# A fused mixer and feed-forward layer on eight cores: another order of the first scan and retrieval, and of one product of up

**Profiler page.** The page is one execution under the profiler, slowest core; times in us unless marked ns, Lnnn a source line. Parts: engine busy times, 40 slices in busy tenths (PEclk is TensorE's granted clock), DMA queues, the critical chain, the costliest instruction groups (busy, mean ns, idle before and its releaser), DMA issues.

```text
span 592.7 us, 8410 instructions; the slowest of 8 cores (589.9 to 592.7 us)
## 1 busy us (share of the span) xinstructions
PE 575.0 (97%) x2778; PEld 262.6 (44%) x2778; DVE 302.3 (51%) x452; ACT 181.6 (31%) x249; POOL 259.5 (44%) x421
## 2 busy tenths in 40 slices
PE   8989999999999999999999998999999999999994
PEld 3444444444444444444444443444444444444442
DVE  3886723364533331121332356988989887323222
ACT  3766841133313341222223223333333333001011
POOL 2677761166403341000012269999899990001010
PEclk9999999999999999999999999999999999999998
DMA  7973039464526466900105740554445500010101
GB/s 212 338 152 54 6 53 156 79 107 72 92 51 106 72 93 111 149 4 2 72 35 109 132 115 36 97 110 78 73 74 103 108 2 1 1 71 36 71 36 72
DMA packets 14202, 49.51 MB, mean 84 GB/s; under 512 B 1744, under 2 KB 3152, under 8 KB 13392
## 3 DMA queue, kind: packets, MB, share of 16 engines
q0 software_dynamic: 8544, 31.46, 32.4%
q1 hardware_dynamic: 5328, 17.45, 8.4%
q10 hardware_dynamic: 288, 0.07, 0.1%
HBM read 72.04 MB, written 8.39 MB: 136 GB/s over the span
## 4 chain that ended last, share of the span: by engine, by line
PE 85%; DMA 4%; issue 3%; DVE 3%; POOL 3%; ACT 1%; DVEq 0%; POOLq 0%; ACTq 0%; SPq 0%
PE pb L462 13%; PE pa L462 13%; PE pc L632 10%; PE pa L632 10%; PE pb L632 7%; PE pc L725 7%; PE pa L725 7%; PE pb L725 6%; PE pc L338 5%; DMA x<-xin 4%; PE psc L725 3%; PE pc L278 1%; PE pt L413 1%; POOL r L248 1%; PE pb L338 1%
## 5 line engine op out<-in xcount | busy, mean ns | idle before, releaser
L243 POOL TENSOR_SCALAR r<-mv 128x1 f32<-128x1 f32 x32 | 6.2, 193 | 187.7 <-DVE mv L645 169.0
L462 PE MATMUL pa<-x2t,wgu 128*128 128x512 f16 x384 | 87.6, 379 | 0.6 <-ACT sil L470 0.6
L462 PE MATMUL pb<-x2t,wgu 128*128 128x512 f16 x384 | 87.8, 379 | 0.0
L632 PE MATMUL pa<-wd,h 128*128 128x512 f16 x276 | 61.5, 379 | 0.0
L632 PE MATMUL pc<-wd,h 128*128 128x512 f16 x276 | 61.5, 379 | 0.0
L462 PEld LDWEIGHTS pa<-x2t,wgu 128*128 128x128 f16 x384 | 37.0, 98 | 44.5 <-issue 1.5
L462 PEld LDWEIGHTS pb<-x2t,wgu 128*128 128x128 f16 x384 | 37.1, 98 | 42.8
L338 PE MATMUL pc<-g,zt 128*128 128x512 bf16 x192 | 44.9, 379 | 1.2 <-DVE zt L312 1.2
L475 DVE SCALAR_TENSOR_TENSOR h<-sil,pb 128x512 f16<-128x512 f16 x24 | 16.5, 687 | 55.1 <-PE pb L462 55.1
L248 POOL TENSOR_TENSOR r<-r,nhf 128x1 f32<-128x1 f32 x64 | 38.2, 598 | 9.6 <-POOL r L243 0.2
L68 POOL DMA_DIRECT2D wgu<-wgu x24 | 14.2, 590 | 62.9 <-PE pb L462 43.4
(11 more groups left out here) (162 smaller groups left out, 884.6 us busy)
## 6 DMA issues: line engine op xcount, KB each, us to landing
wgu<-wgu POOLq DMA_DIRECT2D x24, 512.0 KB, 7.2
wp<-wgu POOLq DMA_DIRECT2D x22, 512.0 KB, 8.0
x<-xin SPq DMA_DIRECT2D x16, 512.0 KB, 7.6
out<-x SPq DMA_DIRECT2D x15, 512.0 KB, 2.6
wd<-wdt POOLq DMA_DIRECT2D x6, 1024.0 KB, 13.0
wph<-wgu POOLq DMA_DIRECT2D x2, 512.0 KB, 10.8
out<-x SPq DMA_DIRECT2D x2, 256.0 KB, 2.2
hkf<-hki SPq DMA_DIRECT2D x1, 394.5 KB, 6.6
```

What stands on the lines that cost most here:

```text
L243: return P.put("gpsimd", lambda e: e.tensor_scalar(dst, src, s1, s2, op0, op1), *toks)
L462: tok = P.put("tensor", lambda e_, d=d: e_.matmul(ten[:, 512 * half:512 * half + 512], WGU[s][:, 1024 * half + 128 * d:1024 * half + 128 * ...
L632: tok = P.put("tensor", lambda e_, fc=fc, e=e: e_.matmul(pair[:, 512 * fc:512 * fc + 512], (H, HB)[hf][e][:, 128 * tl:128 * tl + 128], WD[ ...
```

**Old kernel.**

- time, median of 3 runs: 594.87 us (594.58 to 595.20)
- the profiled execution's own time: 594.62 us
- its span in the profile, slowest core: 592.7 us (cores 589.9 to 592.7)
- PE busy: 575.0 us (97%)
- PE weight load busy: 262.6 us (44%)
- DVE busy: 302.3 us (51%)
- POOL busy: 259.5 us (44%)
- ACT busy: 181.6 us (31%)
- PE's share of the chain that ended last: 85%
- PE busy from 0 to 12 us: 9.47 us
- PE busy from 20 to 60 us: 37.12 us of 40
- PE busy from 340 to 440 us: 97.92 us of 100
- DVE and POOL busy from 380 to 440 us: 52.86 and 55.72 us of 60

**Task.**

```python
def attn(x, bind_key, unbind_key, gate, decay):          # x: 8 x 2048 x 1024
    bound = circ_conv(x, bind_key)
    d = sigmoid(decay)
    decay_matrix = where(diff >= 0, d ** maximum(diff, 0), 0)     # diff = t - s
    hologram = einsum('ts,bsd->btd', decay_matrix, bound)
    return x + gate * circ_corr(hologram, unbind_key)

def ffn(x, w_gate, w_up, w_down):                         # 3072 x 1024, int32, times 1/127
    return (silu(x @ wg.T) * (x @ wu.T)) @ wd.T

x = x + layernorm(attn(layernorm(x)))
x = x + layernorm(ffn(layernorm(x)))
```

**Patch.** The decay factor is made on POOL and ACT (exp, ln with a bias of one, exp) with the sign moved into the constants, and no longer by a sigmoid with a DVE operation between; an exp on a constant is issued at the start. The key products and the copy of the strip are done in halves, with the first scan between the halves, and the six filler matmuls behind the key products are gone. Both halves of the first retrieval stand ahead of the scans of tiles 1 to 3. In `pair`, P5 of up stands behind P2 and P7 of gate. The first sums of weights are queued half after tile 5 of `down(0, ...)` and half after tile 6.

```diff
-    t = P.put("scalar", lambda e: e.activation(SIG[:], SCA[:, 0:1], AF.Sigmoid, bias=Z[:], scale=1.0), ld_sca, ms_z)
-    t = P.put("vector", lambda e: e.tensor_scalar(SIG[:], SIG[:], 1e-18, None, ALU.max), t)
-    t = P.put("scalar", lambda e: e.activation(LND[:], SIG[:], AF.Ln, bias=Z[:], scale=1.0), t)
-    tk_lf = P.put("scalar", lambda e: e.activation(LF[:, 0:128], CST[:, 0:128], AF.Exp, bias=Z[:], scale=LND[:]), t, ld_cst)
+    def decay_chain():
+        P.put("scalar", lambda e: e.activation(ONCE[:], NHF[:], AF.Exp, bias=0.0, scale=1.0), ms_nh)
+        t = P.put("gpsimd", lambda e: e.tensor_scalar(LND[:], SCA[:, 0:1], -41.446532, -1.0, ALU.max, ALU.mult), ld_sca)
+        t = P.put("scalar", lambda e: e.activation(SIG[:], LND[:], AF.Exp, bias=0.0, scale=1.0), t)
+        t = P.put("scalar", lambda e: e.activation(LND[:], SIG[:], AF.Ln, bias=1.0, scale=1.0), t)
+        tk["lf"] = P.put("scalar", lambda e: e.activation(
+            LF[:, 0:128], CST[:, 0:128], AF.Exp, bias=0.0, scale=LND[:]), t, ld_cst)
...
-    def key_products():
-        for fc in range(2):
-            for a in range(ND):
...
+    def key_products(fc):
+        for a in range(ND):
+            tk[f"pg{fc}"] = P.put("tensor", lambda e, a=a: e.matmul(
...
-                z0[a // 4] if t == 0 else zt[ch][a], tk['g'], [free[k] for k in keys], sig=(a == ND - 1))
+                z0[a // 4] if t == 0 else zt[ch][a], tk['gr'], tk['g1'], [free[k] for k in keys], sig=(a == ND - 1))
...
-    st0 ln0 hc0 gm0 lm0 xz1:P xz0:A st1 le0 ln1 st2 sf0 gs0 st3 ln2 pw0 zf1:A gb0 ln3 zf0:D xh2:A st4 ra0
-    xh1:A xh3:P st5 ln4 sn0 sn2 en0:D sn1 ln5 en2:A st7 sn5 en1:A sn7 xh4:A sn3 xh5:P sn4 en3:D en5:A sn6
-    en4:D rb0 ln7 en6:A st6 en7:A ra1 xh7:A s80 vv0 ln6 st8 rb1 lp0 sq0 xh6:A ra2 la0 vv1 xo0 rb2 lp1 sq1
+    dc0 st0 ln0 hc0 gm0 lm0 xz1:P xz0:A st1 sf0 gm1 gs0 ln1 zf1:A zf0:D gb0 le0 xh1:P st2 gs1 ln2 xh2:A st3
+    ra0 ln3 rb0 pw0 xh3:P st4 st5 ln4 sn0 sn2 en0:D sn1 ln5 en2:A st7 sn5 en1:A sn7 xh4:A sn3 xh5:P sn4 en3:D en5:A sn6
+    en4:D ln7 en6:A st6 en7:A ra1 xh7:A s80 vv0 ln6 st8 rb1 lp0 sq0 xh6:A ra2 la0 vv1 xo0 rb2 lp1 sq1
...
-    def gate_strip():
-        tk["g0"] = free["pc"] = P.put("scalar", lambda e: e.activation(
-            G[:, 0:1024], PC[:], AF.Identity, bias=0.0, scale=SCA[:, 1:2]), tk["pg"])
+    def gate_strip(fc):
+        tk[f"g{fc}"] = P.put("scalar", lambda e: e.activation(
+            G[:, 512 * fc:512 * fc + 512], PC[:, 512 * fc:512 * fc + 512], AF.Identity, bias=0.0, scale=SCA[:, 1:2]),
+            tk[f"pg{fc}"])
+        if fc == 1:
+            free["pc"] = tk["g1"]
...
-        "gm": lambda t, g: (key_products(), warm(6)),
+        "gm": lambda t, g: key_products(t),
...
-    def weight_sums(k, *toks):
+    def weight_sums(k, *toks, ms=(0, 1)):
...
-        for m in range(2):
+        for m in ms:
...
-            p5[m] = block(k, m, 5, c[m], True, False)
             if m == 0:
+                p5[0] = block(k, 0, 5, c[0], True, False)
                 while late:
                     late.pop(0)()
...
         use[("u3", 0)] = silu_part(1, U3[0][:], c22[0])
+        p5[1] = block(k, 1, 5, c[1], True, False)
         free[a[1]] = u1[1]
...
         if tl == 5:
             load_pair(2, dn_end[(0, 3)])
+            weight_sums(0, store[4], ms=(0,))
         if tl == 6:
-            weight_sums(0, store[4], store[5])
+            weight_sums(0, store[4], store[5], ms=(1,))
```

More of the change, by code:

```diff
@@ L129, in build_nc @@
     SCA, SIG, LND, S8 = col("sca", 2), col("sig", 1), col("lnd", 1), col("s8", 8)
-    Z, NHF = col("z", 1), col("nhf", 1)
+    Z, NHF, ONCE = col("z", 1), col("nhf", 1), col("once", 1)
     R1, NB1 = col("r1"), col("nb1")
@@ L195, in warm @@
                 PB[:, 0:512], WARM[:, 0:128], WARM[:], start=True, stop=True), ms_w, sig=(i == n - 1))
-    t = P.put("scalar", lambda e: e.activation(SIG[:], SCA[:, 0:1], AF.Sigmoid, bias=Z[:], scale=1.0), ld_sca, ms_z)
-    t = P.put("vector", lambda e: e.tensor_scalar(SIG[:], SIG[:], 1e-18, None, ALU.max), t)
-    t = P.put("scalar", lambda e: e.activation(LND[:], SIG[:], AF.Ln, bias=Z[:], scale=1.0), t)
-    tk_lf = P.put("scalar", lambda e: e.activation(LF[:, 0:128], CST[:, 0:128], AF.Exp, bias=Z[:], scale=LND[:]), t, ld_cst)
+    def decay_chain():
[5 more added lines that the diff above has]
+            LF[:, 0:128], CST[:, 0:128], AF.Exp, bias=0.0, scale=LND[:]), t, ld_cst)
     def key_cast():
         tk["hk"] = P.put("vector", lambda e: e.tensor_copy(HK[:], HKF[:]), ld_hk)
-    def key_products():
-        for fc in range(2):
-            for a in range(ND):
[L210 to L213, removed]
+    def key_products(fc):
+        for a in range(ND):
+            tk[f"pg{fc}"] = P.put("tensor", lambda e, a=a: e.matmul(
+                PC[:, 512 * fc:512 * fc + 512], HK[:, 135 * fc + a:135 * fc + a + 128],
+                HK[:, 270 + a:270 + a + 512], start=(a == 0), stop=(a == ND - 1)),
+                tk["hk"], sig=(a == ND - 1))
     tk = {}
@@ L524, in build_nc @@
         "hc": lambda t, g: key_cast(),
-        "gm": lambda t, g: (key_products(), warm(6)),
-        "gs": lambda t, g: gate_strip(),
-        "gb": lambda t, g: const("g", P.put("vector", lambda e: e.tensor_copy(G[:, 1024:1408], G[:, 0:384]), tk["g0"])),
+        "gm": lambda t, g: key_products(t),
+        "dc": lambda t, g: decay_chain(),
+        "gs": lambda t, g: gate_strip(t),
+        "gb": lambda t, g: const("gr", P.put("vector", lambda e: e.tensor_copy(G[:, 1024:1408], G[:, 0:384]), tk["g0"])),
         "lm": lambda t, g: const("l", P.put("vector", lambda e: e.tensor_tensor(
-            L[:, 0:128], LF[:, 0:128], CST[:, 128:256], ALU.mult), tk_lf)),
+            L[:, 0:128], LF[:, 0:128], CST[:, 128:256], ALU.mult), tk["lf"])),
         "le": lambda t, g: const("l2", P.put("scalar", lambda e: e.activation(
-            L[:, 128:512], CSE[:], AF.Exp, bias=Z[:], scale=LND[:]), ld_cse)),
+            L[:, 128:512], CSE[:], AF.Exp, bias=0.0, scale=LND[:]), ld_cse)),
         "pw": lambda t, g: const("pw", P.put("scalar", lambda e: e.activation(
-            PW[:], CSP[:], AF.Exp, bias=Z[:], scale=LND[:]), ld_csp)),
+            PW[:], CSP[:], AF.Exp, bias=0.0, scale=LND[:]), ld_csp)),
         "sf": lambda t, g: scan_first(),
@@ L883 @@
     csti = np.ascontiguousarray(np.concatenate(
-        [np.maximum(jj - q, 0)[:, :128], jj[:, :128] >= q], axis=1).astype(np.float16))
-    csei = np.ascontiguousarray((jj - q)[:, 128:].astype(np.float16))
-    cspi = np.ascontiguousarray(np.broadcast_to(jj + 1, (128, 512)).astype(np.float16))
+        [-np.maximum(jj - q, 0)[:, :128], jj[:, :128] >= q], axis=1).astype(np.float16))
+    csei = np.ascontiguousarray((q - jj)[:, 128:].astype(np.float16))
+    cspi = np.ascontiguousarray(np.broadcast_to(-jj - 1, (128, 512)).astype(np.float16))
     idni = np.eye(128, dtype=np.float16)
```

**Estimate beforehand.** PE, busy 575.0 of 592.7 us, was taken as the bound, so only its waits could be won: 0.2 us at the start plus 1.1 us at the first pair, 1.3 us, giving 593.6 us, range 592.5 to 594.9.

**After the run.** About level: a run takes 0.28% less time than it did.

The changed kernel takes 593.37 us (median of 20 runs) against 594.93 us for the kernel before (20 runs). The ratio is 0.9972, with a 95% interval of 0.9965 to 0.9980: 0.28% faster, 1.6 us. Four of the 20 executions of each kernel fell into a slower state of the chip, over 60 us longer; the medians are of all 20, the ratio of the other 16. The profiled execution has a span of 591.0 us on its slowest core (588.6 to 591.0), 592.7 us before.

The account below looks back on a forecast made before the run.

Parts of the forecast that it names:

- the forecast's sum: Whole kernel: 0.2 us won at the start plus 1.1 us at the first pair, 1.3 us in all, giving 593.6 us.
- The first pair of gate and up: Start of the pair products: ACT's copy moves up by 2.2 us; of 1.7 us of waits 0.7 remain, 1.0 to 1.2 won.
- one block less to run before P2: First pair: PE has one block less before P2, whose copy ends near 357.4 us; P7 waits for DVE until 358.6.
- The new start: Kernel start: a 1.2 us wait and 1.4 us of filler matmuls go, yet only 0.2 us is counted as won.
- The reason given: Start: in-order DVE waits 1.43 us for tile 7's x transfer until 22.59 us, then is nearly always busy.
- PE wait longer near 45 us: Start: PE reaches its 0.9 us wait for DVE's zt (L286) earlier and waits longer, as DVE's chain is unchanged.
- The ways to the other side: Alternatives to the forecast: later pairs waiting more, 596.0 us, or the start's whole lead passing on, 592.3 us; no separate chances given.
- PE waiting more in most of the later pairs: Pair products: PE waits 0.2 us more in most of 12 pairs, 2.4 us lost against 1.3 won, 596.0 us; no separate chance.
- The whole lead of the start passing on: Start: its whole lead of some 1.5 us reaches the end, giving 592.3 us; transfers speak against it; no separate chance.

**Why the prediction was right.**

The forecast was 593.6 us and the kernel takes 593.37 us (before: 594.93 us). The main cause is the one that the forecast's sum rested on: a small operation on POOL (a power, which ACT's copy of the last down tile of the first half needs) stood in POOL's queue behind eight weight sums. With four of the eight queued one tile earlier it runs at 354.35 us instead of 356.75, ACT's copy at 355.06 instead of 357.44, and on the slowest core PE's waits of 1.2 us for that copy and 0.3 us for the sums vanish. With this edit alone the kernel took 593.14 us against 595.09 us of the kernel before beside it (0.9973, interval 0.9961 to 0.9985), as much as the whole change.

- The first pair of gate and up, forecast at 1.1 us (1.7 us of waits, of which 0.7 remain): the stretch from its first block product to its eleventh (P3 of gate) fell from 10.79 to 9.56 us in the mean over the cores, 1.23 us, and from 11.15 to 9.74 us on the slowest core. The slowest core has 0.24 + 0.55 = 0.79 us of waits left. The forecast was worked out on that core; on four of the eight the wait for the copy had been 0.53 us and not 1.2, and three of these lost a wait that the forecast did not name, of 0.43 to 0.70 us for DVE's sums of tokens, which POOL's weight sums had slowed.
- P5 of up, the block product that now runs behind P2 and P7 of gate: the forecast had it in the sum without a price of its own ("one block less to run before P2"), and this is its weak step. One block less is a cost, since PE has nothing else to do until P1's copy and DVE's partial sum are there. P5 put back in the changed kernel shortened the first pair from 9.56 to 8.94 us, and P5 later alone made the kernel before 0.28% slower (596.86 us, ratio 1.0028, interval 1.0019 to 1.0037). So the 1.23 us are 1.86 us from the split of the weight sums less about 0.6 us from P5. The forecast's number came out right because it was worked out for both edits together.
- The new start (decay factor, key products in halves, first scan and retrieval earlier), forecast at 0.2 us (PE gets ahead by some 1.5 us and gives nearly all of it back): three executions with the new start had their first gate product at 58.01, 58.38 and 58.40 us in the mean over the cores, three with the old at 58.40, 58.43 and 58.46; 0.17 us between the means, within the scatter. The reason given was that DVE, in order, waits for tile 7's x transfer near 22 us and hardly rests afterwards. That PE waits for DVE's chain held: with tile 7's statistics moved behind two evictions PE's wait of 1.25 us fell to 0.32 us, and yet the kernel took 594.81 us, 1.4 us more than the changed one, because DVE's chain ran 1.0 us later. The place was wrong: the forecast had PE wait longer near 45 us, but that wait is 0.85 us after 0.86, and the lead is gone 20 us sooner, in a new wait of 1.25 us in front of the second tile's retrieval.
- Not in the forecast: every kernel with the new start takes 0.3 us more from the first gate product to the first pair product (293.22 to 293.33 us against 292.93 to 292.98 us). PE waits 0.80 us instead of 0.57 for the first silu there, behind a gap on POOL. That cancels what the start gives: the new start with the split, P5 left where it was, took 592.74 us, the split without the new start 593.14 us, and the two intervals overlap. The new start alone took 595.32 us, ratio 1.0007 (0.9998 to 1.0016). So of the sum's two terms the 0.2 us were not there, and the total came out near by the other one.
- The ways to the other side: PE waiting more in most of the later pairs was priced at 2.4 us. From P3 of the first pair to the end of the pairs the stretch is 138.85 us against 138.78. The whole lead of the start passing on, for 592.3 us, did not happen either.

**What to carry to other kernels.**

When an engine waits for a copy, follow the copy's scalar back to its queue: an operation of half a microsecond behind several of 1.2 us each sets the time, and moving the bulk work to where its inputs are ready cost nothing here, because the engine that it slowed had idle time behind it. A reordering that goes around a wait should be priced again once the wait is gone, since what covered it may then be what filled PE's time. An engine that runs ahead wins only as far as the next thing that it shares with a chain bound elsewhere, here a transfer and an in-order DVE.

**What was not expected of the hardware.**

**A gap on POOL that comes with the new start.** On all eight cores of every trace, the tb that runs beside the first gate products starts 0.18 us after the end of its mb in the kernels with the old start, and 0.47 to 0.48 us after it in those with the new one. The timeline of POOL in the changed kernel:

```profile
59.95 0.29 POOL L246 TENSOR_SCALAR mb<-sx,mv 128x1 f32<-128x1 f32 x1
60.73 0.28 POOL L246 TENSOR_SCALAR tb<-mb 128x1 f32<-128x1 f32 x1 [0.48 <-POOL mb L246]
```

The 0.3 us go down the line: nb, ACT's x2s, the load of the activation table, the first silu, and PE's wait for it, 0.80 us instead of 0.57. The new start has two operations more in POOL's stream (the first one of the decay factor, and tile 1's normalised x). The same 0.3 us come up at two more places, again on all eight cores of the four kernels with the new start and of no other: near 129 us in front of a power (0.45 us after 0.15), and at the turn to the pair products, in front of a power in three of them (0.44 after 0.15) and, in the kernel with the new start alone, between two weight sums. Its POOL timeline, core 0:

```profile
344.81 1.78 POOL L704 TENSOR_TENSOR ws<-wp 128x512 f16<-128x512 f16 x1 [1.42 <-DMA out<-x]
347.02 1.16 POOL L704 TENSOR_TENSOR ws<-ws,wp 128x512 f16<-128x512 f16 x1 [0.43 <-POOL ws L704]
```

These two operations are 0.14 us apart in the kernel before. The last gap stands one operation earlier in POOL's count in this kernel than in the other three, on an operation of another kind. That speaks for the place in the stream rather than the kind of operation, but no run moved one instruction alone, and the cause stays open.

**Two inputs from SBUF on DVE beside POOL's sums.** The last operation of a down tile on DVE (v and x, 128 x 1024 in f32) took 1.28 us at the sixth tile before. With the first sums queued there it took 3.07 to 3.08 us on all eight cores of two traces. DVE's timeline in the changed kernel:

```profile
334.25 3.07 DVE L660 SCALAR_TENSOR_TENSOR x<-v,gf,x 128x1024 f32<-128x1024 f32 x1 [2.50 <-ACT v L658]
```

It cost nothing there, since DVE then idles 3.62 us for PE. It did cost where DVE's four sums of tokens met POOL's weight sums. The last of them takes 1.19 us in the kernel before, and PE waits for it in front of P6 of gate (DVE's and PE's timelines, core 0):

```profile
350.90 1.19 DVE L669 TENSOR_TENSOR wgu<-x2t,wgu 128x512 f16<-128x512 f16 x1
352.45 1.02 PE L725 MATMUL pb<-wgu,ws 128*128 128x512 f16 x4 [0.69 <-DVE wgu L669]
```

With the sums split, POOL is done before it on every core, it takes 0.43 us, and the wait is gone. DVE's timeline of core 0 in the changed kernel:

```profile
351.59 0.43 DVE L676 TENSOR_TENSOR wgu<-x2t,wgu 128x512 f16<-128x512 f16 x1
```

So the split won in two ways: in the mean over the cores PE's idle time in the kernel before was 0.87 us for the copy, on all eight, and 0.25 us for these sums, most of it on three. No run parts the two in the kernel's whole time. The Trainium skill's GPSIMD Engine Reference, section Key points, says that POOL shares its SBUF interfaces with DVE and contends with DVE instructions that have two SBUF inputs; the trace agrees, with 3.07 us against 1.28 us and 1.19 us against 0.43 us.

**The clock after a wait.** With P5 later alone, core 0 had PE nearly idle for 1.80 us at a granted clock of 1.00, and in the next 3.20 us the granted clock was 0.52, near the lower level of 1.2 GHz. The windows view of that core has span, busy time of each engine (PE first), clock, DMA share and GB/s:

```profile
356.30:358.10 1.80, 0.10 (x2) 0.06 (x2) 0.49 (x1) 1.77 (x3) 1.60 (x3) 1.00 0.00 0
358.10:361.30 3.20, 3.20 (x8) 1.01 (x9) 2.00 (x3) 1.00 (x2) 3.20 (x3) 0.52 0.40 164
```

The first pair took 12.81 us on this core against 11.84 to 11.92 us on four others with the same wait, which kept their clock: 0.9 us on top, on the slowest core. It may be part of why that kernel lost 1.7 us and not 0.6; one trace cannot show how often it comes. The mean granted clock that every execution has on record for each core points the same way: over nine executions of this kernel it was 0.995 or less on 23 of 72 cores, whose mean span was 594.3 us against 591.8 us of the others, and over 26 executions of the kernel before beside it on 13 of 208. Where in these executions the clock was lower is not on record.

**One table load for exp and ln.** The old start loaded ACT's table twice, 1.28 us each, at 7.27 for the sigmoid and at 9.21 for ln. The new one loads it once, ahead of the data, and ln at 7.66 follows exp without a load. ACT's timeline in the changed kernel:

```profile
2.04 1.28 ACT L200 ACT_TABLE_LOAD   x1 [2.04 <-POOL nhf L186]
3.33 0.20 ACT L200 ACTIVATE once<-nhf 128x1 f32<-128x1 f32 x1
7.37 0.20 ACT L202 ACTIVATE sig<-lnd 128x1 f32<-128x1 f32 x1 [3.84 <-POOL lnd L201]
7.66 0.20 ACT L203 ACTIVATE lnd<-sig 128x1 f32<-128x1 f32 x1
```

The Trainium skill's ScalarE: Activation LUTs, section Table sets: the hidden batching unit, names one set that holds both ln and exp; the trace agrees. The decay row was ready at 9.46 us instead of 11.44, and the kernel did not gain by it, for the reason above.
